# Unit 0 of an interaction kernel in parts of one and three tiles in place of two and two

## The edit

Unit 0's first part becomes one tile and its second three. The products of the second part, its turns and its first layer are set between steps 1 to 7; the last chunk of its first layer is a plain matmul with 32 rows of `f0s`, without a split. Unit 1's pick, split, turns and products move from steps 1 to 17 to steps 9 to 20, and its first layer to steps 18 to 26. Blocks of f1 are split at other steps, and VectorE makes five lower parts and GpSimd three, before three and five. The parts of f0's last chunk (`f0p`) are made at step 9. GpSimd's gathers of units 0 and 1 stand in a row in both kernels.

```diff
-PARTS = [(0, 0, W // 2), (0, W // 2, W // 2)] + [(u, 0, W) for u in range(1, UNITS)]
-FIRST_PARTS = 2
-FIRST_PRODUCTS = [0, 1, LAST, 2, 3]
-FIRST_LAYER1 = [0, 1, 2, 3, LAST]
+FIRST_TILES = (1, TILES - 1)
+FIRST_PARTS = len(FIRST_TILES)
+PARTS = [(0, 0, P), (0, P, W - P)] + [(u, 0, W) for u in range(1, UNITS)]
...
-F1_POOL = [2, 3, 4, 5, 6]
-F1_DVE = [0, 1, 7]
-AT_F1_LAST = 5
+F1_POOL = [3, 5, 6]
+F1_DVE = [0, 1, 2, 4, 7]
+AT_F1_LO = {1: [2], 3: [4], 5: [7]}
+AT_F1_HI = {1: [4], 2: [5], 3: [6], 5: [7]}
...
-AT_X_0 = 10
+AT_X_0 = 13
...
+AT_LO_Z_0 = {CHUNKS - 1: 20, LAST: 22}
...
-AT_F0_HI = 1
-AT_LAYER1_0 = [3,4,5,6,7]
-AT_HI_0, AT_LO_0, AT_RELU_0, AT_Z1_0 = 10, 11, 11, 15
+AT_LAYER1_1 = [18, 20, 22, 24, 26]
+AT_HI_1, AT_LO_1, AT_RELU_1, AT_Z1_1 = 26, 27, 28, 30
+AT_F0_HI, AT_F0_PARTS = 6, 9
+AT_TURN_0 = {1: 0, 2: 1, 3: 2, 4: 3, 5: LAST}
+AT_PRODUCT_PART = {1: [0, 1], 3: [2, 3], 5: [LAST]}
+AT_LAYER1_0 = [3, 4, 5, 6, 7]
+AT_X_PART, AT_HI_0, AT_LO_0, AT_RELU_0, AT_Z1_0 = 4, 7, 7, 8, 12
...
-AT_PICK = {1: 1}
-AT_X_HI = {1: 3}
-AT_X_LO = {1: 6}
-AT_TURN = {1: {9: 0, 10: 1, 12: 2, 14: 3, 16: LAST}}
-AT_A_COPY = {1: 7}
+AT_PICK = {1: 9}
+AT_X_HI = {1: 10}
+AT_X_LO = {1: 11}
+AT_TURN = {1: {12: 0, 13: 1, 15: 2, 17: 3, 19: LAST}}
+AT_A_COPY = {1: 12}
...
-AT_TURNED_PRODUCT = {1: [10, 12, 13, 15, 17]}
-AT_TURNED_HI_Z = {1: [12, 13, 15, 17, 18]}
+AT_TURNED_PRODUCT = {1: [13, 14, 16, 18, 20]}
+AT_TURNED_HI_Z = {1: [14, 16, 17, 19, 21]}
...
-WARM = (10, 4, 1, 3)
+WARM = (8, 3, 1, 3)
...
# TensorE, ahead of the steps
-            for place in FIRST_PRODUCTS:
+            for place in range(NC):
                 turn_first(0, place)
+            for c in range(NC):
+                layer1(0, c)
             pe.wait_ge(a_copied[0], 1)
             pick_first(1)
-            for c in FIRST_LAYER1:
-                layer1(0, c)
-            pe.wait_ge(x_hi_done, 2)
-            pe.wait_ge(x_lo_done, 2)
-            for place in FIRST_PRODUCTS:
-                turn_first(1, place)
...
# ScalarE, ahead of the steps
-            upper_of_w1([0, 1])
+            upper_of_w1([0])
             first_hi(0)
-            upper_of_w1([2])
...
+            first_a(0)
+            upper_of_w1([1, 2])
+            hi(0)
+            first_hi(1)
+            relu_1(0)
+            first_a(1)
             upper_of_w1([3])
-            first_hi(1)
-            upper_z(0, LAST)
-            upper_of_w1([4, 5])
-            hi(0)
-            upper_of_w1([6])
-            relu_1(0)
-            upper_z(1, LAST)
...
# VectorE, ahead of the steps
-            lower_of_w1(F1_DVE[:-1])
+            lower_of_w1([0])
             first_lo(0)
-            turn_x(0, 0, TILES // FIRST_PARTS)
-            for c in FIRST_PRODUCTS:
+            turn_x(0, 0, 1)
+            for c in range(NC):
                 product(0, c)
-            lower_z(0, LAST)
+            lower_of_w1([1])
+            lo(0)
             first_lo(1)
...
-            lo(0)
-            for c in FIRST_PRODUCTS:
-                product(1, c)
-            lower_z(1, LAST)
-            turn_x(0, TILES // FIRST_PARTS, TILES // FIRST_PARTS)
...
```

More of the change, by code:

```diff
@@ L113, in slots_in_order @@
         for q in range(STEPS):
+            if u == 0 and q in AT_TURN_0:
+                slots.append((0, AT_TURN_0[q]))
             if q in AT_TURN.get(u + 1, {}):
@@ L306, in f1_block, with first_cols, first_b_bank @@
             return slice(c * HB * FEATS, (c + 1) * HB * FEATS)
-        def first_bank(place):
-            return y_ps[(place + 1) % BANKS]
+        def first_cols(half):
+            return slice(PARTS[half][1], PARTS[half][1] + PARTS[half][2])
+        def first_b_bank(half, place):
+            return y_ps[(SLOTS.index((0, place)) if half else place + 1) % BANKS]
         def part_of(u, tile=0):
-            return u + 1 if u else tile * P // (W // FIRST_PARTS)
+            return u + 1 if u else min(tile, 1)
         def product_at(part, c):
-            return part * NC + (FIRST_PRODUCTS.index(c) if part < FIRST_PARTS else c) + 1
+            return part * NC + c + 1
         def hi_z_to(part, c):
-            if part < FIRST_PARTS:
-                return part + 1
-            return FIRST_PARTS + (part - FIRST_PARTS) * NC + c + 1
+            return (part - FIRST_PARTS) * NC + c + 1
         @block.sync
@@ L335, in _ @@
                     sp.wait_ge(f1_in[c - F1_IN_FLIGHT], 16)
-                elif c == F1_EARLY:
-                    sp.wait_ge(gathered[1], 16 * TILES // FIRST_PARTS)
                 sp.dma_start(f1_raw[:, f1_block(c)], f1[:, f1_block(c)]).then_inc(f1_in[c], 16)
@@ L473, in pick_first @@
             def pick_first(half):
-                pe.wait_ge(gathered[half], 16 * TILES // FIRST_PARTS)
-                n = TILES // FIRST_PARTS
-                src = rows[:, 0, half * n * COLS:(half + 1) * n * COLS]
+                n = FIRST_TILES[half]
+                pe.wait_ge(gathered[half], 16 * n)
+                at = PARTS[half][1]
+                src = rows[:, 0, at // P * COLS:(at // P + n) * COLS]
                 for r in range(ROWS_PT):
-                    dst = with_step(turn_ps[:, half * n * P + r * COLS:half * n * P + r * COLS + 1], [[P, n], [1, COLS]])
+                    dst = with_step(turn_ps[:, at + r * COLS:at + r * COLS + 1], [[P, n], [1, COLS]])
                     last = nc.tensor.matmul(dst, pick[:, r, :], src.rearrange("p (k d) -> p k d", k=n),
@@ L484, in turn_first @@
             def turn_first(half, place):
-                cols = slice(half * W // FIRST_PARTS, (half + 1) * W // FIRST_PARTS)
-                nc.tensor.matmul(first_bank(place)[:, cols], turns[:, place, :], x_first[:, cols], start=True,
+                if half:
+                    wait_bank(SLOTS.index((0, place)))
+                cols = first_cols(half)
+                nc.tensor.matmul(first_b_bank(half, place)[:, cols], turns[:, place, :], x_first[:, cols], start=True,
                                  stop=True).then_inc(first_b, 1)
@@ L492, in wait_bank @@
                 if slot < BANKS:
+                    if slot:
+                        pe.wait_ge(products, product_at(0, slot - 1))
                     return
@@ L496, in wait_bank @@
                     v, place = before
-                    pe.wait_ge(products, product_at(part_of(v), place))
+                    pe.wait_ge(products, product_at(part_of(v, TILES - 1), place))
                 elif OWNER[before] == "V":
@@ L527, in layer1 @@
                 dst = cur_ps[:, cols]
-                first, last = c == 0, c == (FIRST_LAYER1[-1] if u == 0 else NC - 1)
+                first, last = c == 0, c == NC - 1
                 if first and part > 0:
@@ L535, in layer1 @@
                     pe.wait_ge(f0_folded, 2)
-                    pe.wait_ge(f0_parted, 3)
+                    pe.wait_ge(f0_in, 16)
                 def tile_first(t):
@@ L542, in tile_first @@
                     return t[:, c, :].rearrange("p (r k d) -> p k r d", r=ROWS_PT, k=TILES)
-                if c == LAST:
-                    pe.wait_ge(lo_z_done[LAST], part + 1)
+                if c == LAST and part < FIRST_PARTS:
+                    pe.wait_ge(products, product_at(part, c))
+                    done = nc.tensor.matmul(dst, f0s[0:FIELDS, :], z_first[0:FIELDS, c, cols], start=first, stop=last)
+                elif c == LAST:
+                    pe.wait_ge(f0_parted, 3)
+                    pe.wait_ge(lo_z_done[LAST], part + 1 - FIRST_PARTS)
                     done = nc.tensor.matmul(dst, f0p[:, :], tile_first(z_hi), start=first, stop=last)
@@ L592, in _ @@
                         sum_columns(u - 1, range(TILES))
+                    if u == 0 and q in AT_TURN_0:
+                        pe.wait_ge(x_hi_done, 2)
+                        pe.wait_ge(x_lo_done, 2)
+                        turn_first(1, AT_TURN_0[q])
                     if u == 0 and q in AT_LAYER1_0:
-                        layer1(1, FIRST_LAYER1[AT_LAYER1_0.index(q)])
-                    if look and q in AT_LAYER1:
-                        layer1(part_of(u + 1), AT_LAYER1.index(q))
+                        layer1(1, AT_LAYER1_0.index(q))
+                    at_layer1 = AT_LAYER1 if u else AT_LAYER1_1
+                    if look and q in at_layer1:
+                        layer1(part_of(u + 1), at_layer1.index(q))
                     if look and u + 1 in TURNED:
@@ L609, in _ @@
                             pe.wait_ge(f1_lo_done, F1_DVE.index(q) + 1)
-                    if u == 0 and 0 < q < BANKS:
-                        pe.wait_ge(products, product_at(1, q - 1))
                     wait_bank(SLOTS.index(step))
@@ L667, in upper_z @@
             def upper_z(part, c):
-                u, at, items = PARTS[part]
-                cols = slice(at, at + items)
                 act.wait_ge(products, product_at(part, c))
-                if part > 0:
-                    act.wait_ge(cur_done, part)
```

(84 more changed lines are left out.)

## The computation

```python
def _cin_forward(inputs, filters):          # inputs (512, 32 fields, 32 columns)
    x0 = inputs; prev = inputs; outs = []
    for W in filters:                       # filter_0 (1, 32*32, 128), filter_1 (1, 32*128, 128)
        z = jnp.einsum('bhd,bmd->bhmd', x0, prev)
        b, h, m, d = z.shape
        cur = jnp.einsum('bpd,pn->bnd', z.reshape(b, h * m, d), W[0])
        cur = jax.nn.relu(cur); prev = cur; outs.append(cur)
    return jnp.sum(jnp.concatenate(outs, axis=1), axis=-1)

e = jnp.stack([tbl_0[ids[:, 0]], ..., tbl_31[ids[:, 31]]], axis=1)
z = _cin_forward(e, (filter_0, filter_1))
h = jnp.concatenate([z, dense_ctx], axis=1)
h = jnp.maximum(h @ W_top1 + b_top1, 0.0)
h = jnp.maximum(h @ W_top2 + b_top2, 0.0)
y = h @ W_top3
```

## The kernel as it stood

| | us |
|---|---|
| time, median of 3 runs | 148.86 (148.26 to 148.94) |
| the profiled execution, its own time | 148.84 |
| its span, slowest core | 147.3 |
| spans of cores 0 to 7 | 143.4, 146.6, 143.1, 147.3, 141.8, 140.7, 141.3, 144.5 |
| busy: TensorE, VectorE, GpSimd, ScalarE | 132.3, 112.2, 107.0, 97.8 |

### Its profile

The page is one execution under the profiler, slowest core; times in us unless marked ns, Lnnn a source line. Parts: engine busy times, 40 slices in busy tenths (PEclk is TensorE's granted clock), DMA queues, the critical chain, the costliest instruction groups (busy, mean ns, idle before and its releaser), DMA issues.

```text
span 147.3 us, 2916 instructions; the slowest of 8 cores (140.7 to 147.3 us)
## 1 busy us (share of the span) xinstructions
PE 132.3 (90%) x598; PEld 110.2 (75%) x598; DVE 112.2 (76%) x322; ACT 97.8 (66%) x316; POOL 107.0 (73%) x76
## 2 busy tenths in 40 slices
PE   0692799993999799999999999999999999999894
PEld 0692688881788478888888888888888888788892
DVE  0171648756899999999787999999798899999110
ACT  3234448546696369999768899976888888790111
POOL 1778574850679984869999998999989988894000
PEclk9999659999699999999999999999999999998555
DMA  2967782001011223210022220000000000000000
GB/s 33 271 158 184 157 229 69 11 13 36 0 4 35 101 101 106 96 44 2 3 103 101 101 100 26 2 4 0 0 2 0 0 4 0 4 0 0 0 0 5
DMA packets 5811, 7.75 MB, mean 53 GB/s; under 512 B 1426, under 2 KB 2834, under 8 KB 5794
## 3 DMA queue, kind: packets, MB, share of 16 engines
q1 hardware_dynamic: 5282, 7.30, 16.0%
q0 software_dynamic: 512, 0.26, 1.9%
HBM read 7.30 MB, written 0.26 MB: 51 GB/s over the span
## 4 chain that ended last, share of the span: by engine, by line
PE 81%; issue 5%; DVE 5%; another core or an unknown queue 2%; ACT 2%; DMA 2%; SPq 1%; DVEq 0%; ACTq 0%
PE y_ps L617 20%; PE y_ps L621 19%; PE y_ps L618 19%; PE cur_ps L549 4%; PE turn_ps L470 3%; PE y_ps L651 2%; PE y_ps L459 2%; DMA twice_sb<-twice 2%; PE y_ps L487 2%; DVE scaled L990 1%; PE cur_ps L556 1%; PE cur_ps L554 1%; PE cur_ps L553 1%; DVE z_hi L845 1%
## 5 line engine op out<-in xcount | busy, mean ns | idle before, releaser
L789 ACT ACTIVATE scaled<-y_ps,x 128x128 f32<-128x128 f32 x260 | 73.8, 376 | 15.3 <-PE y_ps L621 14.0
L990 DVE SCALAR_TENSOR_TENSOR scaled<-y_ps,x,scaled 128x128 f32<-128x128 f32 x252 | 69.6, 346 | 9.7 <-PE y_ps L621 5.7
L433 POOL TENSOR_TENSOR scaled<-scaled 128x1024 f32<-128x1024 f32 (+3 forms) x24 | 59.9, 2495 | 4.6 <-ACT scaled L789 2.2
L617 PE MATMUL y_ps<-f_hi,cur_hi 128*128 128x512 f32 x128 | 52.0, 406 | 1.0 <-DVE z L836 0.9
L618 PE MATMUL y_ps<-f_lo,cur_hi 128*128 128x512 f32 x128 | 50.7, 396 | 0.0
L621 PE MATMUL y_ps<-f_hi,cur_lo 128*128 128x512 f32 x128 | 50.6, 395 | 0.0
L617 PEld LDWEIGHTS y_ps<-f_hi,cur_hi 128*128 128x128 f32 x128 | 24.5, 192 | 6.8 <-issue 1.8
L621 PEld LDWEIGHTS y_ps<-f_hi,cur_lo 128*128 128x128 f32 x128 | 24.5, 191 | 5.4
L618 PEld LDWEIGHTS y_ps<-f_lo,cur_hi 128*128 128x128 f32 x128 | 24.5, 191 | 4.8
L392 POOL DMA_INDIRECT rows<-table,index x16 | 15.9, 991 | 4.6 <-issue 3.6
L401 POOL TENSOR_TENSOR z_lo<-z,z_hi 128x512 fp32r<-128x512 f32 x9 | 11.5, 1297 | 8.4 <-ACT z_hi L674 8.3
(11 more groups left out here) (76 smaller groups left out, 115.7 us busy)
## 6 DMA issues: line engine op xcount, KB each, us to landing
b_rows<-xt_dram SPq DMA_DIRECT2D x10, 256.0 KB
f_raw<-f SPq DMA_DIRECT2D x8, 256.0 KB, 3.9
wt_sb<-wt SPq DMA_DIRECT2D x2, 512.0 KB, 5.3
w_sb<-w SPq DMA_DIRECT2D x1, 576.0 KB
a_rows<-xt_dram SPq DMA_DIRECT2D x2, 256.0 KB
rows<-table,index POOLq DMA_INDIRECT x16
xt_dram<-rows SPq DMA_DIRECT2D x4, 64.0 KB
ident<-eye SPq DMA_DIRECT2D x1, 64.0 KB, 3.3
```

The source lines that it names most:

```text
L433: nc.gpsimd.tensor_tensor(t[:, :, 0:half, :], t[:, :, 0:half, :], t[:, :, n - half:n, :], ALU.add).then_inc(level_done, 1)
L617: nc.tensor.matmul(bank[:, :], hi, f1_hi[:, f1_block(c)], start=True, stop=False)
L789: mul = nc.scalar.mul(scaled_rows[:, first + r, :], y_bank(u * STEPS + q)[:, r * FEATS:(r + 1) * FEATS], x[:, u, j * FIELDS + h:j * FIELDS ...
L990: nc.vector.scalar_tensor_tensor(acc, y_bank(step)[:, r * FEATS:(r + 1) * FEATS], x[:, u, j * FIELDS + h:j * FIELDS + h + 1], acc, ALU.mul ...
```

## Measured

Run time went up by 5.7%.

The changed kernel takes 157.57 us, median of 4 runs (157.34 to 157.79), where the kernel before takes 148.90: a ratio of 1.057, 95% interval 1.045 to 1.069. By the medians it is 8.7 us slower; I had forecast 3.4 us faster.

A forecast was written before the change was run, and what follows sets the result against it. TensorE was taken to bound the kernel once it has work. Step 8 some 6 us earlier, less 2.5 to 3 us given back, made net 3 to 3.5 us: 145.5 us, range 142.3 to 149.2.

The forecast's parts named there:

- Steps 1 to 7 wait for the DMA of f1's blocks, so step 8 comes ten us after step 0: Steps 0 to 8: waits for f1's blocks put step 8 at about 24 us, some 6 us earlier than before.
- One tile in place of two brings step 0 to about 14 us: Ahead of step 0: waiting for one tile, with half-wide picks, turns, products and first layer, puts it at about 14 us.
- Two warming matmuls fewer and narrower picks and turns help: Ahead of step 0: two warming matmuls go and picks and turns are half as wide, within step 0's about 14 us.
- Unit 1's work behind step 8 is part of 2.5 to 3 us that are given back: Behind step 8: unit 1's pick, parts and turns cost TensorE about 1 us; with VectorE's added parts, 2.5 to 3 us.
- The way to the other side: VectorE, full from 40 to 62 us, delays unit 1; TensorE waits over 6 us, ends at 150 us; chance slower 0.19.
- Once it has work, TensorE's steps run back to back to the end: Second layer: three-matmul steps keep TensorE busy to the end, which moves by step 8's shift less what is put behind.

## Afterwards

### Why the prediction was wrong

**The main cause of the loss is an order in VectorE's program.** Each of f1's eight blocks is split into an upper and a lower part before a step can use it. In the changed kernel VectorE makes the lower parts of blocks 2 and 4 behind products of unit 0's second part, and those products wait for turns that TensorE issues just ahead of steps 2 and 4. So TensorE waited for VectorE (1.72 us ahead of step 2, 0.88 ahead of step 4, on the slowest core) and VectorE for TensorE, in a ring, and after the first wait TensorE ran at half its clock for a while (matmuls 0.43 us apart in place of 0.23). Steps 0 to 8 took 16.2 us in place of 8.8 on the slowest core. With only these two lower parts moved ahead in VectorE's program, the stretch shortened to 12.6 us (median of eight cores, from 16.2) and the time from 157.57 to 154.40; with the lower parts split over GpSimd and VectorE as in the kernel before, to 12.0 and 153.81. The page "PSUM — Partial Sum Buffer" of the Trainium skill (section "Engine vs sequencer instructions") says that VectorE's queue is strictly first in, first out; the trace agrees, with a lower part that starts at 24.37 us although the upper part that it reads was done at 14.6.

Step 8 was forecast at 24 us and came at 36.91 on the slowest core, 12.9 us later: 6.2 of them lie in steps 0 to 8 and 6.7 ahead of step 0. The steps of the prediction, one by one:

- *Steps 1 to 7 wait for the DMA of f1's blocks, so step 8 comes ten us after step 0.* This step failed: it took 16.2 us. From step 0 on ScalarE waited for no block's DMA on the slowest core, nor on the core where step 0 came earliest (14.47). I took the pace of the blocks as the limit, put the second part's turns and products between these steps at nothing, and did not follow VectorE's instructions in the order of its program, which the diff shows in full: products first, lower part behind them, in the same step.
- *One tile in place of two brings step 0 to about 14 us.* This step failed as well: it came at 20.68 on the slowest core (21.46 before). One core did get there, at 14.47; its granted clock was 1.00 in the 8 us ahead of step 0. On the three others of its die, the one with the shorter spans, the clock granted in those 8 us was 0.64 to 0.73, and step 0 came at 16.50 to 17.51 (18.42 to 21.33 on that die before the change, at 0.95 to 1.00). On the slowest core the clock was 0.50, so that the pick of the three other tiles, which stands ahead of step 0, took 2.02 us in place of the 1.13 of that one core, and VectorE paused for 3.75 us on top. Over the eight cores the pick starts at 9.95 us in the median while it waits for one gather, and at 9.96 in the kernel before while it waits for two, so the smaller part bought nothing there. On balance one tile did not pay: with parts of two and two tiles, on top of the lower parts split as in the kernel before, the time fell from 153.81 to 151.00. On the die with the shorter spans step 0 then came 1.1 us later, but step 16 came 0.8 us earlier.
- *Two warming matmuls fewer and narrower picks and turns help.* The diff takes out three (ten to eight, and four to three). No run puts them back alone, so whether they would have held the clock ahead of step 0 stays open.
- *Unit 1's work behind step 8 is part of 2.5 to 3 us that are given back.* Steps 8 to 16 are 0.5 us longer and steps 16 to 32 1.5 us, in the median. With unit 1's work at its old steps (and the lower parts split as before) steps 16 to 32 returned to 15.6 us, but steps 0 to 16 grew by as much, so a net cost of the later steps is not shown.
- *The way to the other side: VectorE is late with unit 1's products and lower parts, TensorE waits over 6 us, and the kernel ends at 150 us.* The right engine at the wrong place. On the slowest core TensorE waited for VectorE 2.78 us ahead of unit 1's first turn, behind pauses of VectorE and ScalarE, and 1.19 and 0.92 ahead of its first layer; that is 4.9 us in steps 8 to 32, where its waits in the same steps before the change were 3.8. What was new stood in unit 0, where VectorE was not full (9.04 of 16.23 us) but held up by order, and the time went beyond this way's 150 us too.
- *Once it has work, TensorE's steps run back to back to the end.* This held from step 32 on: 90.6 us in the median before, 90.5 after.

What adds up to the loss of about 9 us: about 3.8 for the ring (157.57 to 153.81), about 2.8 for parts of one and three (to 151.00), and 2.4 that remain against the kernel before (148.62). Steps 16 to 32, 1.5 us longer in all variants but the one with unit 1's work put back, and steps 0 to 8, still 10.2 against 8.6, stand for the rest. These are sums of medians from two sets of runs, in which the kernel before took 148.30 and 148.62, and the pauses are in them. On the die with the shorter spans the median spans over all executions give 4.0 for the ring (149.6 to 145.5 us), 1.5 for the parts (to 144.0) and 1.6 to 2.1 that remain (to 142.4 and 141.9 in the two sets): the ring is the largest part either way, and the size of the second is less sure.

### What to carry to other kernels

An engine that is busy half of a stretch can still set its length: what matters is what stands ahead of an instruction in its own program, and what that waits for. When a diff moves work between engines, write down for each moved instruction which one it now stands behind, and follow that one's wait back; if it leads to the engine that waits for the moved instruction, there is a ring, and it costs the round trip each time, and the clock on top. Splitting work smaller to start sooner gains only what lies behind the wait in front of it: here the first pick still started at 9.95 us, the smaller part brought step 0 about 1 us sooner on the die with the shorter spans, and the larger second part cost about 2 us behind it.

### What the runs showed of the hardware

Cutting 1.3 us of TensorE's work made the kernel no faster while the ring stood (158.48 us against 157.57) and 0.6 us faster once it was gone (153.24 against 153.81, in different sets of runs; steps 0 to 8 11.2 us against 12.0): the same work had no price and then a price. With the ring standing, the cut came with a lower granted clock in steps 0 to 8, 0.72 against 0.89 in the median of eight cores.

Pauses of about 2 to 4 us on VectorE and ScalarE, put down to "remote" or to a matmul that had long ended, appear on some cores and not on others, in the kernel before too (ScalarE until 12.99 us) and in every variant. In the changed kernel three cores of one die show the pause ahead of the first products and the other die's cores do not; in the second set of runs it was cores of the other die. On core 3 of the changed kernel the instruction queues moved nothing in two of them (12.1 to 15.8 us and 39.8 to 43.5), and what they are stays open.
